# First mixer: the subtraction of the softmax maximum moves from POOL's program into DVE's, and the K low parts get new places there

## The chip, the cores and the metric

One core of one Trainium2 chip runs the whole program. The metric is device time in microseconds (us), the median of the runs shown; every run is one execution of the same program. Five engines work beside each other, each through its own list of instructions in order: PE (TensorE, matrix products), DVE (VectorE), ACT (ScalarE), POOL (GpSimd) and SP (SyncE, which only issues transfers). They meet through semaphores: an instruction adds to one when it is done, another engine waits until it has reached a count, and everything behind that wait on the waiting engine waits too.

## The reference, cut to what matters

The network has four layers, each a mixer with a residual, then a gated feed-forward part of four experts. The change lies in the mixer of layer 0, windowed attention with a relative position bias:

```
xw = windows of 8 x 8 positions            # L = 64 positions a window, C = 96 channels
q, k, v = xw @ w_qkv.T + b_qkv             # 12 heads of 8 channels
attn = einsum('nhld,nhmd->nhlm', q, k) * scale + bias
attn = softmax(attn, axis=-1)
out = einsum('nhlm,nhmd->nlhd', attn, v) @ w_proj.T + b_proj
```

The softmax is computed as exp(z - max z). Its division is not done on the 64 columns: a column of ones beside V gives the sum of the row, and the result of the product with V is divided by it.

## The kernel before, in words

x has 4 images of 96 x 32 x 32. They are cut into 8 chunks of 512 positions; a chunk is 8 windows, taken as four pairs p = 0..3. One pair stands on 128 partitions (two windows of 64 positions), and its scores are 128 x 768 numbers: 12 heads by 64 columns. All names below begin with `l0_`.

The work of one pair goes round four engines:

1. PE computes the scores (`scores`, L849 and L850) into two PSUM banks that all pairs share.
2. DVE scales them and adds the bias into SBUF (`softmax`, L970), which frees the banks, and takes the maximum of each head's row (L973).
3. POOL subtracts the maximum in place (`subtract`, L980).
4. ACT takes the exponential in place (`exp_scalar`, L1120).
5. PE turns the six 128 x 128 blocks (`turn`, L859), ACT copies them out of PSUM (`take_turned`, L1126), PE multiplies with V (`values`, L870).
6. DVE divides by the sums (`average`, L993 reciprocals and L1000 products), PE turns the result (`result`, L883), ACT copies it out (`take_result`, L1138).

After the four pairs of a chunk come the projection (`project`, L888), its evacuation by ACT (L1143), the turn back (L479) and the residual (`add_update`, L485 on DVE).

Beside this, the next chunk c+1 is made ready. PE computes its K in three groups g = 0, 1, 2 into two PSUM banks in turn (`k_tensor`, L798 to L800). ACT copies a group out at reduced precision (`take_k`, L1108), DVE computes what the copy lost (`k_low`, L1018), and only this frees the bank: group 2 waits for the low part of group 0, and V (`v_tensor`, L823), which uses the bank of group 1, waits for the low part of group 1. POOL then spreads each group of K over the heads with a mask (`mask_keys`, L1204), which also waits for the group's low part. DVE takes V out of PSUM (`take_values`, L1012). Q follows in the same way (`q_tensor`; `take_q`, L1115; `q_low`, L1027). The chunk after that, c+2, is normalised by DVE (`norm_stats` and `norm_rstd`, L415 to L430 and L392 to L400; `norm_apply`, L440), turned by PE (`turn_chunk`, L471), taken out by ACT twice, once as it is and once at reduced precision (`take_chunk`, L1099 and L1101), and POOL subtracts the two for a low part (`split_chunk`, L1210).

The order of each engine's instructions is written out by hand in `l0_tensor`, `l0_vector`, `l0_scalar` and `l0_pool`; there is no planner. In one pass of the body over chunk c, DVE does: softmax(c,1), the statistics of c+2, softmax(c,2), average(c-1,3), K low parts 0, 1 and 2 of c+1, V of c+1, softmax(c,3), average(c,0), Q low parts 0 and 1, the normalisation of c+2, Q low part 2, average(c,1), softmax(c+1,0), the residual of c-1, average(c,2). POOL does: subtract(c,2), the three masks of c+1, subtract(c,3), subtract(c+1,0), subtract(c+1,1), the split of c+2. ACT takes, for each pair, the turned block of one pair and then the exponential of the next. PE, in the part that matters, does: turn(c,0), scores(c,2), values(c-1,3), result(c-1,2), K groups 0, 1, 2, V, turn(c,1), scores(c,3). Two bodies stand before and behind a loop of two passes; in the last two chunks parts of the preparation fall away and work for later layers is put in their places: `late_taps` and `late_splits` (L777, L783 to L786) on DVE, and on POOL the clearing of two buffers (L1241), which waits until the scores of the last pair are there.

The wait that the change touches, in POOL's program:

```
pool.wait_ge(s.l0_soft, i + 1)
pool.tensor_tensor(z3, z3, rsum[...] spread over 64 columns, ALU.subtract).then_inc(s.l0_sub, 1)
```

Of the kernel before, what the change touches and what calls it, by code (L numbers as in the profile page):

```python
# [19 lines left out]
ALU = mybir.AluOpType  # L20
# [5 lines left out]
P = 128  # L26
# [6 lines left out]
WS, NH, HD = 8, 12, 8  # L33
WL = WS * WS
NG, GH = 3, 4
# [43 lines left out]
def need(engine, sem, count):  # L79

    if not (isinstance(count, int) and count <= 0):
        engine.wait_ge(sem, count)


def metaformer_kernel(nc, d, out):
    ctx = ExitStack()
    with ctx:
# [3 lines left out]
        def sem(name):  # L91
            return ctx.enter_context(nc.semaphore(name))
# [34 lines left out]
        def view(shape, at=None, of=arena, size=ARENA):  # L127
            n = 1
            for m in shape[1:]:
                n *= m  # L130
            at = top[0] if at is None else at
            top[0] = at + n
            assert top[0] <= size, top[0]
            v = of[0:shape[0], at:at + n]
            if len(shape) == 2:
                return v
            names = [chr(97 + i) for i in range(len(shape) - 1)]
            return v.rearrange(f"p ({' '.join(names)}) -> p {' '.join(names)}",
                               **{n: m for n, m in zip(names, shape[1:])})
# [5 lines left out]
        sbuf_s = view([P, 2, NH * WL])  # L145
# [5 lines left out]
        rsum = view([P, 2, NH])  # L151
# [94 lines left out]
        class s:  # L246
# [64 lines left out]
            l0_kst = sem("l0_kst")  # L311
            l0_s_ready = sem("l0_s_ready")
            l0_s_used = sem("l0_s_used")
            l0_sub = sem("l0_sub")
            l0_exp = sem("l0_exp")
            l0_pt_ready = sem("l0_pt_ready")
            l0_pt_evac = sem("l0_pt_evac")
            l0_pv_ready = sem("l0_pv_ready")
# [76 lines left out]
        def newton_step(st, v, y, t1, t2):  # L395

            dve = st.engine
            st.link(dve.tensor_tensor(t1, y, y, ALU.mult))
            st.link(dve.scalar_tensor_tensor(out=t2, in0=t1, scalar=-0.5, in1=v, op0=ALU.mult, op1=ALU.mult))
            st.link(dve.scalar_tensor_tensor(out=y, in0=t2, scalar=1.5, in1=y, op0=ALU.add, op1=ALU.mult))  # L400
# [21 lines left out]
        def norm_rstd(st, eps, count=TPC, parts=range(4)):  # L422

            dve = st.engine
            v, y, t1, t2 = (nwt[:, i, 0:count] for i in range(4))
            for part in parts:
                if part:
                    newton_step(st, v, y, t1, t2)
                else:
                    st.link(dve.tensor_scalar(v, meanvar[:, 0:count, 1], eps, None, ALU.add))  # L430
                    newton_start(st, v, y, t1)
# [530 lines left out]
        def l0_softmax(dve, c, p):  # L962

            i = 4 * c + p
            dve.wait_ge(s.l0_s_ready, i + 1)
            need(dve, s.l0_pt_ready, i - 1)
            z = sbuf_s[:, p % 2, :]
            z3 = z.rearrange("q (h m) -> q h m", m=WL)
            sc = PS[:, 2:4, :].rearrange("q a b -> q (a b)")[:, 0:NH * WL]
            dve.scalar_tensor_tensor(out=z, in0=sc, scalar=SCALE, in1=bias.rearrange("q h m -> q (h m)"),  # L970
                                     op0=ALU.mult, op1=ALU.add).then_inc(s.l0_s_used, 1)
            dve.wait_ge(s.l0_s_used, i + 1)
            dve.tensor_reduce(rsum[:, p % 2, :], z3, AX.X, ALU.max).then_inc(s.l0_soft, 1)  # L973

        def l0_subtract(pool, c, p):

            i = 4 * c + p
            pool.wait_ge(s.l0_soft, i + 1)
            z3 = sbuf_s[:, p % 2, :].rearrange("q (h m) -> q h m", m=WL)
            pool.tensor_tensor(z3, z3, rsum[:, p % 2, :].unsqueeze(2).to_broadcast((P, NH, WL)), ALU.subtract  # L980
                               ).then_inc(s.l0_sub, 1)

        def l0_average(dve, c, p):

# [30 lines left out]
        def l0_k_low(dve, c, g):  # L1015

            dve.wait_ge(s.l0_qk_evac, 6 * c + g + 1)
            dve.tensor_tensor(krh[64:P, g, :], PS[64:P, g % 2, 0:4 * WL], krh[64:P, g, :].bitcast(F32), ALU.subtract  # L1018
                              ).then_inc(s.l0_qk_low, 1)
# [10 lines left out]
        def l0_vector(dve):  # L1030
            def body(b, first, last):
                for j in range(2):
                    c, tail, more, ahead = 2 * b + j, not (first and j == 0), not (last and j), not last
                    st = Steps(dve, s.prep_steps, PREP_STEPS, c + 2)
                    l0_softmax(dve, c, 1)
                    if last and j:
                        ffn_first_low(dve, 0)
                    if ahead:
                        norm_stats(st, c + 2, c + 2)
                        norm_rstd(st, 1e-6)  # L1040
                    l0_softmax(dve, c, 2)
                    if tail:
                        l0_average(dve, c - 1, 3)
                    if more:
                        for g in range(NG):
                            l0_k_low(dve, c + 1, g)
                        l0_take_values(dve, c + 1, 1 - j)
                    else:
                        late = Steps(dve, s.late_steps, 0, 0)
                        late_taps(late)  # L1050
                    l0_softmax(dve, c, 3)
                    l0_average(dve, c, 0)
                    if more:
                        l0_q_low(dve, c + 1, 0)
                        l0_q_low(dve, c + 1, 1)
                    else:
                        late_splits(late)
                    if ahead:
                        for part in range(2):
                            norm_apply(st, c + 2, c + 2, j, part)  # L1060
                        st.close()
                    if more:
                        l0_q_low(dve, c + 1, 2)
                    l0_average(dve, c, 1)
                    if more:
                        l0_softmax(dve, c + 1, 0)
                    if tail:
                        add_update(dve, c - 1, c - 1, TR)
                    if last and not j:
                        ffn_first_norm(dve, 0)  # L1070
                    l0_average(dve, c, 2)

            norm_chunk(dve, 0, 0, 0, 1e-6, 0)
            bias_vector(dve)
            for g in range(NG):
                l0_k_low(dve, 0, g)
            l0_take_values(dve, 0, 0)
            for g in range(NG):
                l0_q_low(dve, 0, g)
            norm_chunk(dve, 1, 1, 1, 1e-6, 1)  # L1080
            setup_vector2(dve)
            dve.wait_ge(s.bias_ready, 16 * 2 * NH)
            l0_softmax(dve, 0, 0)
            body(0, True, False)
            with dve.Fori(1, B - 1) as b:
                body(b, False, False)
            body(B - 1, False, True)
            l0_average(dve, NCH - 1, 3)
            add_update(dve, NCH - 1, NCH - 1, TR)
# [122 lines left out]
        def l0_pool(pool):  # L1212
            def body(b, first, last):
                for j in range(2):
                    c, more, ahead = 2 * b + j, not (last and j), not last
                    l0_subtract(pool, c, 2)
                    if more:
                        for g in range(NG):
                            l0_mask_keys(pool, c + 1, 1 - j, g)
                    l0_subtract(pool, c, 3)  # L1220
                    if more:
                        l0_subtract(pool, c + 1, 0)
                        l0_subtract(pool, c + 1, 1)
                    if ahead:
                        l0_split_chunk(pool, c + 2, j)

            l0_split_chunk(pool, 0, 0)
            for g in range(NG):
                l0_mask_keys(pool, 0, 0, g)
            l0_split_chunk(pool, 1, 1)  # L1230
            split_low(pool, 0)
            l0_subtract(pool, 0, 0)
            l0_subtract(pool, 0, 1)
            body(0, True, False)
            with pool.Fori(1, B - 1) as b:
                body(b, False, False)
            body(B - 1, False, True)

            pool.wait_ge(s.l0_s_ready, 4 * NCH)
            for i, pad in enumerate((padh, padl)):  # L1240
                pool.memset(pad.bitcast(F32), 0.0).then_inc(s.pads_zero, 1)  # L1241
                pool.wait_ge(s.pads_zero, i + 1)
# [346 lines left out]
        def ffn_first_low(dve, l):  # L1589
            ffn_take_low(dve, l, 0)  # L1590
# [595 lines left out]
```

## Time and profile before

| what | value |
|---|---|
| median of 3 runs | 1468.78 us (1466.56 to 1476.24) |
| the profiled execution | 1468.95 us, its span 1467.2 us, mean granted TensorE clock 0.834 |
| PE busy over the span | 1142.9 us, 78% |
| DVE busy | 1119.5 us, 76% |
| ACT busy | 802.5 us, 55% |
| POOL busy | 221.1 us, 15% |

The first mixer's pairs run from about 76 to 318 us of the span: the first L970 begins at 76.0, the last residual of the mixer at 318.46. The profile's TensorE clock is given as a share of full speed: 1.00 is 2.4 GHz, 0.50 is 1.2 GHz, and a stretch in between is a mixture of the two. Times in rows are counted from the start of the span, and the bracket at the end of a timeline row is how long the engine sat idle before it and what ended that.

### The profile page before, as it was taken

What the parts mean: (1) busy time and instruction counts of PE and PEld (TensorE: products, weight loads), DVE (VectorE), ACT (ScalarE), POOL (GpSimd) and SP (SyncE); (2) the same over time, 40 slices, a digit from 0 to 9 for tenths busy, and PEclk for the clock granted to TensorE, in tenths of its full rate; (3) what the DMA queues carried; (4) which work ended last, traced back from release to release, by engine and by line L of the source; (5) the groups of instructions that cost most, each with busy time, mean ns of one, the idle gap of its engine ahead of it and who ended that gap; (6) DMA issues with size and microseconds to landing.
All of it is one profiled execution on the core that took longest, in us unless ns stands there. A gap on an engine that the chain in (4) does not pass through costs nothing.

```text
span 1467.2 us, 18540 instructions
## 1 busy us (share of the span) xinstructions
PE 1142.9 (78%) x5466; PEld 850.4 (58%) x5466; DVE 1119.5 (76%) x3278; ACT 802.5 (55%) x1319; POOL 221.1 (15%) x146
## 2 busy tenths in 40 slices
PE   4678788788999656999988899997263545299998
PEld 2377778776777444677766667774132322167776
DVE  6576776758788675888854678877999999878775
ACT  0233343437888413788851478887143333268887
POOL 3343443410000100000010000004131406000000
PEclk9777786859999855999999999998565656589999
DMA  4210000000000100000010000000000000000000
GB/s 99 11 33 1 1 0 0 1 1 1 1 1 1 33 1 1 1 0 1 1 33 1 1 1 1 1 1 1 0 1 0 0 1 0 0 1 12 11 7 17
DMA packets 15194, 10.16 MB, mean 7 GB/s; under 512 B 12267, under 2 KB 13852, under 8 KB 15108
## 3 DMA queue, kind: packets, MB, share of 16 engines
q1 hardware_dynamic: 15108, 9.12, 3.1%
q8 instruction: 41, 0.67, 0.2%
q14 instruction: 45, 0.37, 0.1%
HBM read 7.15 MB, written 1.57 MB: 6 GB/s over the span
## 4 chain that ended last, share of the span: by engine, by line
PE 43%; DVE 32%; issue 16%; ACT 6%; POOL 2%; DVEq 0%; DMA 0%; ACTq 0%; POOLq 0%; SPq 0%
PE PS L490 5%; PE PS L492 4%; PE PS L491 4%; PE PS L1386 4%; PE PS L1389 4%; PE PS L1387 4%; DVE arena_r L1375 3%; PE PS L1349 3%; DVE stage L440 2%; ACT PS L1365 2%; PE PS L471 2%; PE PS L870 1%; DVE T L1403 1%; ACT oc L1335 1%; DVE stats L415 1%
## 5 line engine op out<-in xcount | busy, mean ns | idle before, releaser
L1375 DVE TENSOR_TENSOR arena_r<-PS,arena_r 128x512 fp32r<-128x512 f32 x384 | 259.4, 686 | 92.9 <-ACT arena_r L1370 89.6
L1365 ACT ACTIVATE PS<-PS,b 128x512 f32<-128x512 f32 x384 | 252.7, 658 | 106.1 <-PE PS L492 96.6
L1370 ACT ACTIVATE arena_r<-PS 128x512 fp32r<-128x512 f32 x384 | 229.3, 597 | 12.2
L1386 PE MATMUL PS<-arena_r,w2h 128*96 128x512 f32 x384 | 153.4, 399 | 0.0
L1389 PE MATMUL PS<-arena_r,w2h 128*96 128x512 f32 x384 | 151.9, 395 | 0.0
L1387 PE MATMUL PS<-arena_r,w2l 128*96 128x512 f32 x384 | 151.7, 395 | 0.0
L1403 DVE SCALAR_TENSOR_TENSOR T<-PS,gout,T 128x96 f32<-128x96 f32 x480 | 118.7, 310 | 36.2 <-PE PS L1349 34.9
L596 POOL TENSOR_TENSOR w1l<-arena,w1h 96x1536 fp32r<-96x1536 f32 x4 | 13.7, 3436 | 682.8 <-ACT w2h L590 682.8
L471 PE MATMUL PS<-ident,stage 128*96 128x128 f32 x256 | 50.0, 330 | 62.1 <-DVE stage L440 41.2
L490 PE MATMUL PS<-xh,w1h 96*128 96x512 f32 x192 | 86.1, 448 | 15.1 <-DVE arena_r L1375 15.1
L1335 ACT ACTIVATE oc<-PS,b 96x512 f32<-96x512 f32 x128 | 86.4, 675 | 8.1 <-PE PS L1389 8.1
L490 PE MATMUL PS<-arena_r,w1h 96*128 96x512 f32 x192 | 82.0, 427 | 8.1 <-DVE arena_r L1375 8.1
L479 PE MATMUL PS<-ident,oc 96*128 96x96 f32 x128 | 23.4, 325 | 78.0 <-DVE T L485 47.6
L440 DVE TENSOR_SCALAR stage<-T,meanvar,nwt 128x96 f32<-128x96 f32 (+1 forms) x256 | 78.1, 367 | 3.0 <-DVE stage L440 1.4
L1387 PEld LDWEIGHTS PS<-arena_r,w2l 128*96 128x96 f32 x384 | 63.2, 164 | 27.3
L1349 PEld LDWEIGHTS PS<-ident,oc 96*128 96x128 f32 x512 | 48.5, 140 | 52.2 <-ACT oc L1335 48.9
L492 PE MATMUL PS<-xl,w1h 96*128 96x512 f32 x192 | 78.5, 409 | 0.0
L491 PE MATMUL PS<-xh,w1l 96*128 96x512 f32 x192 | 78.5, 409 | 0.0
L1389 PEld LDWEIGHTS PS<-arena_r,w2h 128*96 128x96 f32 x384 | 62.3, 162 | 27.6
L492 PE MATMUL PS<-arena_r,w1h 96*128 96x512 f32 x192 | 75.8, 395 | 0.0
L1349 PE MATMUL PS<-ident,oc 96*128 96x96 f32 x512 | 69.2, 258 | 8.2 <-ACT oc L1335 5.3
L491 PE MATMUL PS<-arena_r,w1l 96*128 96x512 f32 x192 | 75.1, 391 | 0.0
(299 smaller groups left out, 2665.5 us busy)
## 6 DMA issues: line engine op xcount, KB each, us to landing
arena<-in_L_ffn_w_dram SPq DMA_DIRECT2D x8, 576.0 KB, 5.6
arena<-in_x_dram SPq DMA_DIRECT2D x4, 384.0 KB, 5.5
out_dram<-arena SPq DMA_DIRECT2D x8, 192.0 KB, 2.0
arena<-arena SPq DMA_DIRECT2D x24, 16.0 KB, 2.9
arena<-in_L_conv_conv_w_dram SPq DMA_DIRECT2D x1, 324.0 KB, 3.1
arena<-in_L_conv_w_qkv_dram SPq DMA_DIRECT2D x1, 108.0 KB
w1raw<-in_L_conv_w_qkv_dram SPq DMA_DIRECT2D x1, 108.0 KB, 2.4
arena<-in_L_ffn_b_dram SPq DMA_DIRECT2D x4, 6.0 KB
```

The source lines that it names most:

```text
L440: ins = dve.tensor_scalar(stage[:, slot, t:t + 1, :], tile(c, t), meanvar[:, first + t, 0:1], nwt[:, 1, first + t:first + t + 1], ALU.subt ...
L490: pe.matmul(o, wh, ah, start=True, stop=False)
L491: pe.matmul(o, wl, ah, start=False, stop=False)
L492: return pe.matmul(o, wh, al, start=False, stop=True)
L1349: ins = pe.transpose(PS[:, YT, t * C:(t + 1) * C], oc[:, e % 2, t * P:(t + 1) * P], ident[0:C, 0:C])
L1365: act.activation(PS[:, k % 3, :], PS[:, k % 3, :], ACT.Gelu, bias=b1[:, l, k:k + 1]).then_inc(s.gelu_done, 1)
L1370: act.activation(hidh[:, k % (DEPTH + 1), :], PS[:, k % 3, :], ACT.Copy).then_inc(s.hi_done, 1)
L1375: engine.tensor_tensor(hidl[:, kk, :], PS[:, k % 3, :], hidh[:, kk, :].bitcast(F32), ALU.subtract).then_inc(s.lo_done, 1)
L1386: pe.matmul(o, w2h[:, k, :], hidh[:, kk, :], start=(j == 0), stop=False)
L1387: pe.matmul(o, w2l[:, k, :], hidh[:, kk, :], start=False, stop=False)
L1389: pe.matmul(o, w2h[:, k, :], hidl[:, kk, :], start=False, stop=(j == KPE - 1)).then_inc(s.w2_done, 1)
L1403: ins = dve.scalar_tensor_tensor(out=hstage[:, 0, t:t + 1, :] if leaves else tile(c, t), in0=PS[:, YT:YT + 1, t * C:(t + 1) * C], scalar=g ...
```

## The change

The subtraction leaves POOL's program and stands in DVE's, in `l0_softmax`, directly behind the maximum, on which it waits. The function `l0_subtract` and its six calls in `l0_pool` go; POOL keeps the masks, the splits and the clearing. ACT's program is the same: one exponential a pair, waiting for the same semaphore, which DVE now raises. In `l0_vector` the three K low parts of c+1, which stood together behind average(c-1,3), are spread: part 0 ahead of softmax(c,2), part 1 behind it, part 2 behind average(c-1,3), where V follows as before.

```
             dve.tensor_reduce(rsum[:, p % 2, :], z3, AX.X, ALU.max).then_inc(s.l0_soft, 1)
-
-        def l0_subtract(pool, c, p):
-
-            i = 4 * c + p
-            pool.wait_ge(s.l0_soft, i + 1)
-            z3 = sbuf_s[:, p % 2, :].rearrange("q (h m) -> q h m", m=WL)
-            pool.tensor_tensor(z3, z3, rsum[:, p % 2, :].unsqueeze(2).to_broadcast((P, NH, WL)), ALU.subtract
-                               ).then_inc(s.l0_sub, 1)
+            dve.wait_ge(s.l0_soft, i + 1)
+            dve.tensor_tensor(z3, z3, rsum[:, p % 2, :].unsqueeze(2).to_broadcast((P, NH, WL)), ALU.subtract
+                              ).then_inc(s.l0_sub, 1)
...
+                    if more:
+                        l0_k_low(dve, c + 1, 0)
                     l0_softmax(dve, c, 2)
+                    if more:
+                        l0_k_low(dve, c + 1, 1)
                     if tail:
                         l0_average(dve, c - 1, 3)
                     if more:
-                        for g in range(NG):
-                            l0_k_low(dve, c + 1, g)
+                        l0_k_low(dve, c + 1, 2)
                         l0_take_values(dve, c + 1, 1 - j)
...
-                    l0_subtract(pool, c, 2)
                     if more:
                         for g in range(NG):
                             l0_mask_keys(pool, c + 1, 1 - j, g)
-                    l0_subtract(pool, c, 3)
-                    if more:
-                        l0_subtract(pool, c + 1, 0)
-                        l0_subtract(pool, c + 1, 1)
                     if ahead:
                         l0_split_chunk(pool, c + 2, j)
...
-            l0_subtract(pool, 0, 0)
-            l0_subtract(pool, 0, 1)
```

Two semaphores also change places in the list of declarations, which changes no instruction.

## Rows read from the trace of the kernel before

**Rows 1.** Stretches from softmax(c,1) to softmax(c+1,1), c = 1 to 5.
```profile
core 0: us, PE busy (x) PEld busy (x) DVE busy (x) ACT busy (x) POOL busy (x), PEclk, DMA share, GB/s
105.30:139.50 34.20, 29.95 (x158) 28.34 (x159) 21.75 (x61) 12.08 (x23) 12.73 (x8) 0.65 0.00 1
139.50:168.69 29.19, 22.27 (x153) 20.40 (x150) 21.68 (x60) 11.71 (x23) 12.72 (x8) 0.82 0.00 1
168.69:197.18 28.49, 22.45 (x154) 20.77 (x154) 21.52 (x61) 11.96 (x24) 12.73 (x8) 0.82 0.00 1
197.18:224.73 27.55, 22.05 (x154) 20.51 (x154) 21.51 (x60) 11.99 (x24) 12.73 (x8) 0.88 0.00 0
224.73:259.08 34.35, 29.48 (x155) 27.92 (x155) 21.70 (x60) 12.14 (x25) 12.73 (x8) 0.65 0.00 0
```

**Rows 2.** DVE's waits in chunk 4: us, times, longest.
```profile
DVE arena_r L1018 <- ACT arena_r L1108: 1.4, 1, 1.4
DVE arena_r L1027 <- ACT arena_r L1115: 1.0, 1, 1.0
DVE arena L993 <- PE PS L870: 0.9, 1, 0.9
DVE arena L1012 <- PE PS L823: 0.8, 1, 0.8
DVE arena L970 <- PE PS L850: 0.7, 2, 0.4
```

**Rows 3.** ACT's waits for POOL, 75 to 318 us.
```profile
ACT arena L1120 <- POOL arena L980: 30.1, 13, 12.0
```

**Rows 4.** Timeline, PE and DVE, chunk 4 (start us, us, engine).
```profile
207.42 0.38 PE L798 MATMUL PS<-xh,arena_r 97*128 97x256 f32 x1 [3.55 <-DVE arena_r L1018]
...
208.49 1.86 PE L823 MATMUL PS<-arena 97*128 97x96 f32 x8
...
212.28 0.96 DVE L970 SCALAR_TENSOR_TENSOR arena<-PS,arena 128x768 f32<-128x768 f32 x1 [0.44 <-PE PS L850]
```

**Rows 5.** Timeline, DVE: softmax(4,0), softmax(4,1) and the statistics.
```profile
192.71 0.96 DVE L970 SCALAR_TENSOR_TENSOR arena<-PS,arena 128x768 f32<-128x768 f32 x1 [0.27 <-PE PS L850]
...
197.18 0.96 DVE L970 SCALAR_TENSOR_TENSOR arena<-PS,arena 128x768 f32<-128x768 f32 x1
198.17 0.95 DVE L973 TENSOR_REDUCE arena<-arena 128x12 f32<-128x768 f32 x1
199.04 0.73 DVE L415 BATCH_NORM_STATS2 stats<-T 128x6 f32 x4
...
200.22 0.48 DVE L430 TENSOR_SCALAR nwt<-meanvar 128x4 f32<-128x4 f32 x1
200.74 1.19 DVE L392 TENSOR_SCALAR nwt<-nwt 128x4 int32<-128x4 int32 x1
201.96 0.17 DVE L393 TENSOR_SCALAR nwt<-nwt 128x4 int32<-128x4 int32 x1
```

**Rows 6.** Timeline, POOL: subtract(4,0), subtract(4,1), split, masks.
```profile
194.73 1.47 POOL L980 TENSOR_TENSOR arena<-arena 128x768 f32<-128x768 f32 x1 [6.60 <-DVE arena L973]
199.20 1.47 POOL L980 TENSOR_TENSOR arena<-arena 128x768 f32<-128x768 f32 x1 [3.00 <-DVE arena L973]
200.63 1.27 POOL L1210 TENSOR_TENSOR xl<-arena,xh 96x512 fp32r<-96x512 f32 x1
...
207.58 5.66 POOL L1204 TENSOR_TENSOR arena_r<-arena_r,arena 128x1024 fp32r<-128x1024 f32 x3
```

**Rows 7.** Timeline, ACT: last high part of chunk 5.
```profile
199.23 0.39 ACT L1101 ACTIVATE xh<-PS 96x256 fp32r<-96x256 f32 x1
```

**Rows 8.** Timeline, layer 3: DVE beside POOL.
```profile
1005.45 3.12 DVE L1958 SCALAR_TENSOR_TENSOR arena<-arena,v3b 96x1024 f32<-96x1024 f32 x1
...
1005.50 2.00 POOL L2092 TENSOR_TENSOR arena<-arena 96x1024 f32<-96x1024 f32 x1 [2.58 <-DVE arena L1956]
```

**Rows 9.** DVE's groups, 1047 to 1053 us.
```profile
L2053 DVE SCALAR_TENSOR_TENSOR arena<-arena 96x1024 f32<-96x1024 f32 x1 | 1.2, 1223 | 0.0
```

**Rows 10.** Timeline, chunk 7: DVE, POOL.
```profile
298.72 2.48 DVE L783 CAST w9h<-arena 96x864 fp32r<-96x864 f32 x1
...
298.73 4.45 POOL L1241 MEMSET arena_r<- 96x2312 f32 x2
```

More of the change, by code:

```diff
@@ L313, in metaformer_kernel @@
             l0_s_used = sem("l0_s_used")
+            l0_exp = sem("l0_exp")
             l0_sub = sem("l0_sub")
-            l0_exp = sem("l0_exp")
             l0_pt_ready = sem("l0_pt_ready")
```

## The prediction

> **What bounds the kernel now.** I began with the stretches, one for each chunk of the first mixer. The reader is to see two kinds of chunk. In chunks 2, 3 and 4 the period is 29.19, 28.49 and 27.55 us, PE is busy 22 us and DVE 21.5, and neither is full; the granted clock is 0.82 to 0.88. In chunks 1 and 5 the period is 34.20 and 34.35, the clock 0.65, and PE alone is busy for 29.95 and 29.48 us [rows 1]. So two limits take turns: a ring of DVE, PE and ACT in which each waits a little for the others, and PE itself when its clock stays at 1.2 GHz.
>
> Then the waits inside the fastest chunk, 4. DVE waits 4.8 us in five places [rows 2], so it is occupied for 27.55 - 4.8 = 22.75 us, gaps between instructions included. PE has one large wait: 3.55 us ahead of K group 2, for the K low part 0, which stands in DVE's list behind the statistics, softmax(4,2) and average(3,3). V follows 1.07 us after that wait, and softmax(4,3) 3.79 us after V's start [rows 4]. This is the wait that ends last.
>
> Last, what POOL's subtraction holds up: ACT waited for it 13 times of 32 and 30.1 us in all, 12.0 of it once [rows 3], at the very start, where the wait is really for the setup. POOL is late seldom, but while it works it stops something else. L430 took 0.48 us from 200.22 to 200.70 and L392 took 1.19 from 200.74 to 201.93 [rows 5]; POOL's subtract(4,1) ends at 200.67 and its split at 201.90 [rows 6]. L393, on the same four columns, takes 0.17 [rows 5]. Both DVE instructions end as POOL's do: they were held.
>
> **The change, part by part.**
>
> *Four subtractions a chunk onto DVE.* No row shows this operation on DVE. The nearest is L970, the same 128 x 768 with two inputs, 0.96 us; with the wait on the step before it, the next begins 0.99 after it [rows 5]. I take 0.99. Below, 0.95 (L973, one input); above, 1.47, what POOL takes [rows 6], or 1.92 a chunk more. Four make +3.96 a chunk. POOL's 4 x 1.47 goes, which buys nothing by itself.
>
> *The statistics run free.* With POOL's subtraction gone and its split not queued behind it, L430 and L392 lose 0.31 and 1.02 us: -1.33 a chunk.
>
> *The split against the new subtraction.* Two SBUF inputs on DVE beside a POOL operation exclude each other here: in layer 3, DVE's L1958 began 0.05 us ahead of POOL's L2092 and took 3.12 us [rows 8], where the same kind alone takes 1.22 [rows 9]; 3.12 - 1.22 = 1.90 is nearly POOL's 2.00. The new subtraction has two SBUF inputs as well. When do they meet? The last high part ends at 199.23 + 0.39 = 199.62 [rows 7], on a chain through subtract(4,0), which ends at 194.73 + 1.47 = 196.20 [rows 6]. On DVE it would end at 192.71 + 2 x 0.99 + 0.96 = 195.65, so the split could start 0.55 earlier, at about 199.1. The subtraction of softmax(4,1) would start at 197.18 + 1.98 = 199.16. That is a tie. If POOL is first, DVE loses nearly 1.25; if DVE is first, POOL's split shifts and meets L430 again for about 0.17. No row decides; I take the middle, +0.7. The Trainium skill (SBUF — State Buffer, section "SBUF: two separate sides") says that such operations take an exclusive lock for the whole instruction and that the first to start gets it. The exclusion is what the trace shows; that DVE lost with a recorded lead of 0.05 us differs from the first-come part, so within a tie the trace speaks for POOL.
>
> DVE's occupied time is then 22.75 + 3.96 - 1.33 + 0.7 = 26.1 us.
>
> *K low parts.* Part 0 now stands ahead of softmax(c,2). Behind its wait are queued softmax(c,2) and all the rest of DVE's list; ACT's copy of group 0 has been ready for long in chunk 4 (DVE found parts 0 and 1 without a wait), so I cost it at nothing; if that cover is gone, at most the 1.4 us for which DVE now waits for group 2 [rows 2]. PE's wait for group 2 nearly vanishes, but V now waits for part 1, which comes 0.99 + 0.99 + 0.87 + 0.43 = 3.3 us after part 0, while group 2 fills 1.07 of it: PE stands 2.2 us there. What is late next is V. From V to softmax(c,3) remain 3.79 us [rows 4], in which DVE has average(c-1,3), part 2 and V's copies, about 2.9 us; so a wait of some 0.9 stays. With small ones I leave 1.0 of the 4.8: the period is 27.1 us.
>
> *ACT and POOL.* ACT's list is unchanged. POOL's masks start when a low part is there: mask 0 takes 5.66 / 3 = 1.89 us [rows 6] and is over within 0.1 of the start of the next subtraction (1.98 behind); masks 1 and 2 fall beside operations that read PSUM. Cost nothing; if it is late, up to 1.89.
>
> *Ends.* At the start ACT's first exponential comes 1.47 - 0.96 = 0.5 earlier. In chunk 7 the clearing on POOL holds two conversions on DVE: 4.45 us from 298.73, and L783 takes 2.48 beside it [rows 10]. It no longer queues behind subtract(7,3), and will start some 3 us earlier, where it meets other DVE work (late_taps). I take 0, between -2 and +3. Chunks 0 and 6 I leave.
>
> *The sum.* Chunks 2 to 4: 2.1 + 1.4 + 0.45 = 3.95. Chunks 1 and 5 are PE's: its K stall goes from 3.55 to about 3.0, so 0.5 each, 1.0. Start 0.5. In all 5.45 off the profiled execution's 1468.95, which is 0.2 above the median of the runs shown: 1463.5, forecast **1463 us**.
>
> **The rivals.**
>
> *A, the clock.* In chunks 1 and 5 PE ran at 1.2 GHz for long after an idle stretch. If the shorter idle stretches keep the clock up, these chunks fall to 27.1 too: 7.1 + 7.25 = 14.35 in place of 1.0, 1450 us. For it: the 3.55 us stall breaks in two. Against: 2.2 us of idle stay, at the same place, and chunk 4 kept 0.88 with the stall.
>
> *B, the lock takes the gain.* Where the subtraction loses each tie, against the split (1.25) and against a mask (1.89), DVE has 22.75 + 3.96 - 1.33 + 1.25 + 1.89 = 28.5, with 1.0 of waits 29.5: chunks 2 to 4 get 0.3, 1.0 and 2.0 longer, the other gains go: 1468.95 + 3.3, so 1472. For it: POOL won the tie in rows 8. Against: POOL is idle in most of the places where a subtraction now stands.
>
> *C, slower.* PE now stops ahead of V in every chunk behind softmax(c,2) and its subtraction, also where DVE is not late. If this keeps the clock at 1.2 GHz, chunks 2 to 4 become like chunk 5: (34.3 - 29.19) + (34.3 - 28.49) + (34.3 - 27.55) = 17.7, less 0.5 at the start: 1486. It decides as soon as all three go; two give about 1479. Against: today's stall is longer and does this in two chunks of five.
>
> *D, it does not do what it says.* If the waits do not close because they follow from PE and ACT alone, 3.96 - 1.33 = 2.63 is added to each of chunks 2 to 4: 1477.
>
> **How the numbers follow.** Forecast 0.46, with a range of its own of 1456 to 1471 from the ends of the lock (0.17 to 1.25), of the last chunk, and of the waits left (0.5 to 1.5); A 0.20; B 0.12; C 0.12; D 0.08; the 0.02 left lies beyond them. One per cent, 14.7 us, is about what a measurement tells from no change: faster is below 1454, slower above 1483.5. Faster: A and a corner of the forecast, 0.24. Slower: C and what is beyond, 0.14. Within: 0.62. The range goes from 1448, just below A, to 1480, above D and the half case of C; C itself and a part of A are left out.
>
> **What would show it.** DVE's L980 successor at 0.95 to 0.96 us where alone, about 2.2 where the lock held it; L430 and L392 at 0.17; PE's wait for group 2 under 1 us and a new one of about 2 us ahead of V (L823); chunks 2 to 4 near 27.1 us with DVE busy some 24 us. It would be wrong if chunks 1 and 5 changed by many us (then the clock decided), or if the new wait ahead of V were over 3 us.

## The result, and the profile of the changed kernel

The changed kernel takes **1500.88 us** (median of 4 runs, 1498.07 to 1502.27), the kernel before 1468.01 beside it: a ratio of **1.0223 [1.0198, 1.0248]**. It is 33 us slower where 5 less were forecast, and lies outside the range of 1448 to 1480 us. The profiled execution took 1501.54 us, its span 1499.4, against 1468.95 and 1467.2.

Nearly all of it lies in the first mixer: its last residual starts at 350.05 us in place of 318.46, 31.6 later, and the span is 32.2 longer. By the stretches from softmax(c,1) to softmax(c+1,1):

| us | start | c = 0 | 1 | 2 | 3 | 4 | 5 | 6 | end |
|---|---|---|---|---|---|---|---|---|---|
| before | 78.80 | 26.50 | 34.20 | 29.19 | 28.49 | 27.55 | 34.35 | 28.19 | 31.19 |
| after | 77.43 | 33.00 | 30.44 | 34.54 | 34.31 | 34.08 | 34.15 | 36.76 | 35.34 |

The stretches of the changed kernel, c = 0 to 5, answer to [rows 1]; behind them stand two pieces of c = 3 and 4. The columns are the same: the stretch and its length, busy time (and count) of PE, PEld, DVE, ACT and POOL, granted clock, DMA share, GB/s.

```profile
77.43:110.43 33.00, 27.27 (x136) 26.06 (x137) 22.84 (x60) 10.39 (x17) 5.69 (x3) 0.60 0.04 8
110.43:140.87 30.44, 24.41 (x153) 22.45 (x151) 24.71 (x65) 11.86 (x23) 6.97 (x4) 0.78 0.00 1
140.87:175.41 34.54, 29.14 (x158) 27.10 (x157) 25.15 (x64) 11.75 (x23) 6.97 (x4) 0.65 0.01 1
175.41:209.72 34.31, 28.93 (x156) 26.67 (x154) 24.91 (x64) 11.81 (x23) 6.97 (x4) 0.65 0.00 1
209.72:243.80 34.08, 28.88 (x155) 26.75 (x155) 24.83 (x64) 11.86 (x23) 6.97 (x4) 0.65 0.00 0
243.80:277.95 34.15, 28.74 (x156) 26.66 (x155) 24.93 (x64) 11.81 (x23) 6.96 (x4) 0.65 0.00 0
206.60:216.80 10.20, 7.28 (x60) 6.45 (x58) 8.87 (x31) 4.80 (x12) 1.27 (x1) 0.99 0.00 0
216.90:240.70 23.80, 21.63 (x96) 20.15 (x97) 15.74 (x34) 6.94 (x12) 5.70 (x3) 0.50 0.00 0
```

In chunks 2 to 5 the period locks to about 34.2 us with a clock of 0.65, the picture that chunks 1 and 5 gave before. The two pieces show how the 0.65 is made: 10.2 us at 2.4 GHz, then 23.8 at 1.2 GHz. In the second piece PE is busy for 21.63 us, DVE for 15.74: PE alone sets the time there. DVE, which now has 24.8 to 25.2 us of work a chunk, would have had room in 34.

PE's two large waits in the mixer, 75 to 345 us (total, times, longest), and the places of chunk 4 on PE's timeline (start, duration; the bracket is the idle time ahead of the row and what ended it):

```profile
PE PS L798 <- DVE arena_r L1013: 15.2, 7, 3.1
PE PS L823 <- DVE arena_r L1013: 13.8, 7, 2.5
```

```profile
217.29 0.58 PE L798 MATMUL PS<-xh,arena_r 97*128 97x256 f32 x1 [2.77 <-DVE arena_r L1013]
...
220.72 2.02 PE L823 MATMUL PS<-arena 97*128 97x96 f32 x8 [1.78 <-DVE arena_r L1013]
...
225.10 2.61 PE L870 MATMUL PS<-arena 128*128 128x36 f32 x12
...
241.26 1.42 PE L870 MATMUL PS<-arena 128*128 128x36 f32 x12
```

L1013 is the K low part (L1018 before). In chunks 1 to 5 PE stops twice, 2.50 to 3.08 us ahead of K group 2 and 1.8 ahead of V, where chunk 4 stopped once, for 3.55 [rows 4]; in chunks 0 and 6 it stands 0.60 and 0.55 us ahead of group 2 and 2.45 ahead of V. Twelve products with V take 2.61 us in the low stretch and 1.42 when the clock is back. From 220.72 to 240.7 PE has no stop at all, and the clock still stays low.

How long that lasts varies without a change of the program. In the kernel before, the stretches behind the stop of chunk 4 (two rows) and of chunk 5 (the last):

```profile
207.40:214.00 6.60, 6.58 (x44) 6.58 (x45) 3.84 (x8) 2.20 (x4) 5.84 (x4) 0.74 0.00 0
214.00:224.70 10.70, 9.07 (x71) 7.85 (x70) 8.26 (x23) 5.80 (x10) 2.94 (x2) 1.00 0.00 0
...
234.90:258.50 23.60, 23.11 (x113) 21.73 (x113) 11.82 (x29) 7.86 (x13) 8.83 (x6) 0.57 0.00 0
```

After a stop of 3.55 us in chunk 4 the clock was full again within 7 us; after one of 3.48 in chunk 5 it was not for most of 23.6 us. The changed kernel gets the second outcome in chunks 0 and 2 to 6.

DVE's and POOL's own times, chunk 4, answer to [rows 5, 6]:

```profile
211.70 1.49 DVE L975 TENSOR_TENSOR arena<-arena 128x768 f32<-128x768 f32 x1
...
214.29 0.17 DVE L430 TENSOR_SCALAR nwt<-meanvar 128x4 f32<-128x4 f32 x1
214.50 0.17 DVE L392 TENSOR_SCALAR nwt<-nwt 128x4 int32<-128x4 int32 x1
...
219.25 0.96 DVE L975 TENSOR_TENSOR arena<-arena 128x768 f32<-128x768 f32 x1
```

```profile
211.11 1.27 POOL L1208 TENSOR_TENSOR xl<-arena,xh 96x512 fp32r<-96x512 f32 x1 [20.81 <-ACT xh L1099]
```

The subtraction takes 0.96 us alone (26 of 32) and longer in the one place a chunk where POOL's split stands beside it: 1.44 to 1.83 in six chunks. L430 and L392 are down to 0.17. The costs on DVE came about as forecast; the time went elsewhere.

### The profile page after: what moved, and what is told of

The parts are those of the page before. It is cut to its first block, busy times and chain, and to the rows that moved or that the text cites. A ratio compares the mean times of both kernels' runs of the same rounds, so it can differ in the third digit from the quotient of the medians.

```text
span 1499.4 us, 18526 instructions
## 1 busy us (share of the span) xinstructions
PE 1164.6 (78%) x5466; PEld 870.2 (58%) x5466; DVE 1146.0 (76%) x3310; ACT 801.4 (53%) x1319; POOL 174.4 (12%) x114
## 4 chain that ended last, share of the span: by engine, by line
PE 49%; DVE 34%; issue 10%; ACT 6%; DVEq 1%; DMA 0%; ACTq 0%; SPq 0%
PE PS L490 5%; PE PS L492 4%; PE PS L491 4%; PE PS L1377 4%; PE PS L1380 4%; PE PS L1378 4%; PE PS L870 3%; PE PS L1340 3%; DVE arena_r L1366 3%; DVE stage L440 2%; ACT PS L1356 2%; PE PS L859 2%; PE PS L471 2%; DVE stats L415 2%; PE PS L1599 1%
```

## The experiments

**First question: which part of the change makes the stops, and do they matter?** Theory 1: the new places of K's low parts. Theory 2: the load of the subtractions on DVE.

*e1, the subtraction on DVE, K's low parts together as before.* Edit to the changed kernel:

```
-                    if more:
-                        l0_k_low(dve, c + 1, 0)
                     l0_softmax(dve, c, 2)
-                    if more:
-                        l0_k_low(dve, c + 1, 1)
                     if tail:
                         l0_average(dve, c - 1, 3)
                     if more:
-                        l0_k_low(dve, c + 1, 2)
+                        for g in range(NG):
+                            l0_k_low(dve, c + 1, g)
```

> The subtraction on DVE, the three K low parts back together behind average(c-1,3). Theory 1 (the places of the K low parts do it: PE stops twice, ahead of group 2 and ahead of V, and its clock then stays at 1.2 GHz for about 24 us of each chunk): the second stop is gone, the first is some 4.5 us; the chunks fall back to 28 to 30 us where the clock comes back soon, 1465 to 1480 us. Theory 2 (the load does it: four more subtractions of 0.96 us on DVE make PE wait longer, wherever the low parts stand): no better than the changed kernel, 1495 to 1510 us.

Measured: 1489.35 us, 1.0143 [1.0097, 1.0189]. Chunk 2, and PE's wait for group 2 in the mixer:

```profile
139.32:170.33 31.01, 22.12 (x155) 20.21 (x154) 24.82 (x65) 11.74 (x23) 6.92 (x4) 0.83 0.01 2
```

```profile
PE PS L798 <- DVE arena_r L1013: 36.4, 7, 7.1
```

The chunks are evenly 30 to 32 us (33.6 in chunk 6), at a clock of 0.83 in chunks 2 and 3. PE stops once, for 5.2 us on average, since the three low parts stand behind two lengthened softmaxes. The time lies between the two expectations: with the subtraction on DVE the old places do better than the new ones here, but the time of before does not come back. So the move of the subtraction is slower with the old places too, by a longer ring and not by a lower clock.

*e2, the other half: the subtraction on POOL, K's low parts spread.* The `l0_vector` part of the diff alone, on the kernel before.

> The subtraction stays on POOL, only the K low parts get their new places. Theory 1: V waits behind softmax(c,2) here too (by 0.99 + 0.87 + 0.43 = 2.3 us after part 0 instead of 3.3), so the clock stays low as in the changed kernel and the time is 1485 to 1500 us. Theory 2: DVE has less to do and PE stops less than before, 1455 to 1470 us.

Measured: 1463.94 us, 0.9972 [0.9945, 1.0000]; chunk 2, and PE's wait for V:

```profile
129.77:157.15 27.38, 23.47 (x154) 21.74 (x154) 21.77 (x61) 11.80 (x24) 12.72 (x8) 0.81 0.01 1
```

```profile
PE PS L823 <- DVE arena_r L1018: 8.2, 7, 1.5
```

The places alone cost nothing: theory 1 falls as the sole cause. The stop ahead of group 2 is nearly gone (1.9 us in all over four), and V's is 1.2 us. Chunks 0 to 4 run at 26.1 to 27.8. This is what the prediction had expected of the places; with the subtraction on DVE it does not come about.

*e3, parts 0 and 1 both ahead of softmax(c,2), on the changed kernel.* The second `l0_k_low` moves up one line.

> The subtraction on DVE, K low parts 0 and 1 both ahead of softmax(c,2), part 2 behind average(c-1,3). PE then has one stop of about 3 us ahead of group 2 and none ahead of V. Theory 1: group 2, V, the turn and the scores follow one another without a gap and the clock comes back soon: 1455 to 1470 us. Theory 2: as the changed kernel less a little, 1490 to 1500 us.

Measured: 1481.28 us, 1.0111 [1.0070, 1.0151]; chunks 3 and 4:

```profile
167.08:196.05 28.97, 22.98 (x156) 20.93 (x157) 26.39 (x65) 11.73 (x23) 6.96 (x4) 0.88 0.00 1
196.05:226.90 30.85, 26.91 (x158) 24.86 (x157) 25.50 (x64) 12.29 (x23) 7.75 (x4) 0.72 0.00 0
```

PE's stop ahead of V is gone, group 2's stays (14.2 us in all), and 19.6 of the 33 us come back, a time between the two expectations again. The clock lies between the two pictures, 0.72 to 0.88 (29.60, 28.97, 31.07, 28.97, 30.85, 30.59, 35.34 us for c = 0 to 6). PE's products with V (L870) now wait for averages instead: 21.5 us in twelve places, against 7.7 in two in the changed kernel.

*e4, the changed kernel with PE kept at work in both stops.* Products whose result nobody reads, into the bank of the turned blocks once ACT has emptied it: 8 ahead of the wait for group 2, 6 ahead of V's. DVE's, ACT's and POOL's programs are untouched.

```
+        def l0_fill(pe, c, slot, count):
+            pe.wait_ge(s.l0_pt_evac, 4 * c - 3)
+            for _ in range(count):
+                pe.matmul(PS[:, 4, 0:CHUNK], weight(wkh, 0, 0), xh[:, slot, :], start=True, stop=True)
...
+                    if fill:
+                        l0_fill(pe, c, slot, fill)
                     pe.wait_ge(s.l0_qk_low, 6 * c + 1)
```

> The changed kernel with idle products put into PE's list, whose result nobody reads: 8 of 128 x 512 ahead of the wait for group 2 and 6 ahead of the wait for V (0.21 us each at 2.4 GHz, 0.43 at 1.2). If PE's low clock is the whole of the loss, it stays at 2.4 GHz in most chunks, which then take what DVE and the waits give, about 27 us: 1450 to 1468 us. If DVE's longer list is the loss and the low clock only its companion, the clock rises and the time stays at 1490 us or more.

Measured: 1465.4 us, 0.9996 [0.9972, 1.0021]; chunks 1 to 4:

```profile
105.04:132.04 27.00, 22.58 (x167) 19.59 (x165) 24.63 (x64) 11.88 (x23) 6.99 (x4) 1.00 0.01 2
132.04:159.52 27.48, 22.86 (x169) 19.84 (x168) 24.99 (x64) 11.77 (x23) 6.97 (x4) 1.00 0.00 1
159.52:187.21 27.69, 23.13 (x170) 20.16 (x171) 25.11 (x64) 11.76 (x23) 6.97 (x4) 1.00 0.00 1
187.21:216.35 29.14, 27.03 (x169) 24.30 (x168) 25.11 (x65) 12.20 (x23) 6.99 (x4) 0.82 0.00 0
```

This is the decisive run. Work was only added, and 35 us came back. The clock is 1.00 in chunks 1 to 3, and the period is 27.0 to 27.7, which is the 27.1 of the prediction's sum; DVE is now full, with some 1 us of waits a chunk. So the loss of the changed kernel is the clock, and what brings it down are for the most part the two stops. They are not all that can: in chunk 4 of e4 it still falls, for some 10 us from 187.9, where PE's longest idle time just before was 0.55 us (up to 187.03).

**Second question: what does the kernel before lose by its clock, and what are the lock and the end worth?**

*e5, the kernel before with 12 such products ahead of group 2.*

> The kernel before with 12 idle products of 128 x 512 in PE's list ahead of its wait for K group 2, and nothing else. If PE's stop there is what lets its clock fall, chunks 1 and 5 (34.20 and 34.35 us) come to 27.5 to 28.5 and the others stay: 1450 to 1458 us. If the clock falls for another reason, it still falls in two chunks or so: 1465 to 1472 us.

Measured: 1447.75 us, 0.9873 [0.9791, 0.9956]; chunks 1 and 2, and the slower chunk 6:

```profile
103.33:130.84 27.51, 24.17 (x164) 21.66 (x162) 21.51 (x61) 11.77 (x23) 12.74 (x8) 0.88 0.00 1
130.84:156.71 25.87, 23.29 (x166) 21.16 (x166) 21.52 (x60) 12.04 (x24) 12.71 (x8) 0.93 0.01 2
...
234.78:266.62 31.84, 25.23 (x176) 22.89 (x176) 22.45 (x73) 12.63 (x26) 12.79 (x8) 0.86 0.01 2
```

The kernel before loses by the same thing, about 1.3%, and more widely than expected: chunks 2 to 4 get shorter too, not only 1 and 5. Its own ring, with PE kept at work, takes 25.9 us and not the 27.55 that its fastest chunk showed; the 27.1 should have been set against that.

*e6, the subtraction on POOL, K spread, 4 products ahead of V and 6 ahead of the next chunk's turn.*

> The subtraction on POOL, K low parts spread as in the change, 4 idle products ahead of V's wait and 6 ahead of the next chunk's turn, where PE waits 1.4 us. If the low clock is all that K low parts' new places leave, chunks take 25.5 to 27 us at 2.4 GHz: 1446 to 1457 us. If DVE, ACT and POOL set the period whatever the clock, about as without the products: 1460 to 1466 us.

Measured: 1459.22 us, 0.9946 [0.9914, 0.9978]; chunks 4 and 5:

```profile
186.65:213.77 27.12, 24.71 (x165) 22.14 (x164) 21.76 (x61) 11.77 (x24) 12.72 (x8) 0.87 0.00 0
213.77:239.27 25.50, 21.92 (x165) 19.21 (x164) 22.50 (x61) 11.76 (x24) 12.69 (x8) 1.00 0.00 0
```

The time lies between the two expectations. Only chunk 5 held the full clock, and it is the shortest chunk of any run here. These fillings do not cover the stops as e5's do, so the run does not tell what the spread order is worth at a full clock; that is left open.

*e7, e4 with POOL's split held back until the subtraction beside it is over.* One more wait in POOL's program:

```
                     if ahead:
+                        pool.wait_ge(s.l0_sub, 4 * c + 6)
                         l0_split_chunk(pool, c + 2, j)
```

> The changed kernel with the idle products (8 and 6), and POOL's split waits for the subtraction of softmax(c+1,1), so that the two no longer meet. If the lock is paid on the path, the subtraction goes from about 1.5 us to 0.96 six times: 2 to 4 us under the filled kernel's 1465.4, so 1461 to 1463 us. If the split then holds the statistics instead, no change: 1464 to 1467 us.

Measured: 1464.35 us, 0.9972 [0.9933, 1.0011]. The subtraction beside the split in chunk 2 of e4 (first) and of e7 (second), with what it does to L430:

```profile
134.02 1.82 DVE L985 TENSOR_TENSOR arena<-arena 128x768 f32<-128x768 f32 x1
```

```profile
134.58 0.96 DVE L985 TENSOR_TENSOR arena<-arena 128x768 f32<-128x768 f32 x1
...
136.64 0.27 DVE L430 TENSOR_SCALAR nwt<-meanvar 128x4 f32<-128x4 f32 x1
```

The lock goes and the time stays, 1464.35 beside 1465.4 with intervals that overlap. What the lock takes, 0.87 us a chunk on average in e4 and 0.64 in the changed kernel, is real on DVE. In e7 the split then holds L430 instead, which takes 0.27 to 0.35 us for 0.17 in chunks 1 to 5. No gain from removing the lock can be measured.

*e8, the changed kernel with the clearing on POOL held back until the last subtraction.* One wait, `pool.wait_ge(s.l0_sub, 4 * NCH)`, ahead of it. The nine taps of `late_taps` on DVE (shortest/median/longest in ns, first and last start in us) in the changed kernel, then in e8:

```profile
L777 DVE TENSOR_SCALAR arena<-arena,dww x9: 250/268/2111, 322.1 to 327.0; 96x96 f32<-96x96 f32 x9
```

```profile
L777 DVE TENSOR_SCALAR arena<-arena,dww x9: 259/260/270, 319.8 to 321.2; 96x96 f32<-96x96 f32 x9
```

> The changed kernel, but POOL's clearing of the two buffers waits for the last subtraction, as it did before. If the clearing's new place is dear (late_taps take 5.14 us beside it, PE stands 6.67 us behind), it is 2 to 4 us faster than the changed kernel: 1496 to 1499 us. If the clearing only holds the conversions in place of the taps, no change: 1499 to 1503 us.

Measured: 1497.83 us, 1.0195 [1.0112, 1.0278]. In the trace the stretch behind softmax(7,1) falls from 35.34 to 31.92 us, close to the 31.19 of before. The medians differ by 3.0 us in the same direction, but the intervals overlap widely: the size fits, the time does not settle it.

**Third question: does K together do better with the clock up, is there more to gain, and which of the two stops does it?**

*e9, e1 with 24 products ahead of group 2.*

> The subtraction on DVE, K low parts together as before, 24 idle products ahead of the wait for group 2 (its stop was about 7 us). With the clock up, DVE's longer list alone is left: chunks 1 to 5 of 27 to 28 us as in the filled change, 1460 to 1470 us. If the 7 us stop itself is the loss and not the clock behind it, chunks stay near 31 us: 1480 to 1490 us.

Measured: 1476.02 us, 1.0056 [1.0029, 1.0082]; chunk 2:

```profile
135.82:165.59 29.77, 26.57 (x179) 23.44 (x178) 24.80 (x65) 11.76 (x23) 6.92 (x4) 0.94 0.00 1
```

The time lies between the two expectations. At a clock of 0.94 the chunk still takes 29.8 us, 2.3 more than e4's. With the subtraction on DVE the new places of K are the better ones, as the change had them, provided the clock is up; without filling they are the worse ones, 1500.88 against 1489.35.

*e10, e5 with 5 products more ahead of each chunk's turn, and 20 in chunk 6.*

> The filled kernel before (12 ahead of group 2) with 5 more ahead of each next chunk's turn and 20 in chunk 6, where PE stands 4.6 us for the first turn of the feed-forward part. If the idle stretch in chunk 6 is what keeps the clock low to the end of the mixer, chunks 6 and 7 lose 4 to 8 us: 1440 to 1445 us. If the wait in chunk 6 is DVE's and not the clock's, 1446 to 1450 us.

Measured: **1446.2 us**, 0.9837 [0.9812, 0.9862], the lowest median here, some 1.6% under the kernel before; chunks 4 and 6:

```profile
181.16:207.02 25.86, 23.14 (x172) 20.37 (x171) 21.51 (x61) 11.79 (x24) 12.69 (x8) 1.00 0.00 0
...
233.26:263.55 30.29, 27.58 (x197) 24.37 (x196) 22.45 (x73) 13.41 (x27) 12.79 (x8) 1.00 0.00 1
```

The clock is 0.93 to 1.00 in chunks 1 to 6, and the periods hardly move against e5 (25.62 to 26.34 in chunks 0 to 5), but for chunk 1, from 27.51 to 25.76; chunk 6 falls from 31.84 to 30.29. What is left there is not the clock. The step in time from e5 is too small to be told apart.

*e11 and e12, the changed kernel with only one of its stops filled: 8 products ahead of group 2 (e11), 6 ahead of V (e12).*

> The changed kernel with the 8 idle products ahead of group 2 only; V's wait stays empty. If the stop ahead of V keeps the clock low by itself, chunks stay near 34 us: 1490 to 1500 us. If the first stop does it, about as with both filled: 1464 to 1472 us.

Measured e11: 1498.43 us, 1.0204 [1.0166, 1.0241]; the profiled execution, 1490.96, is the fastest of its four, so that its trace shows the kernel better than its median. Chunk 4, and the wait for V that is left:

```profile
195.16:229.72 34.56, 31.64 (x166) 29.55 (x165) 25.20 (x65) 12.20 (x23) 6.97 (x4) 0.65 0.00 0
```

```profile
PE PS L833 <- DVE arena_r L1023: 12.8, 6, 2.5
```

> The changed kernel with the 6 idle products ahead of V only; the wait for group 2 stays empty. If the first stop makes the clock fall, but the filled stretch to V lets it come back early, 1470 to 1485 us; if V's stop is the one that matters, 1464 to 1472 us; if any of the two stops is enough, 1490 to 1500 us.

Measured e12: 1484.01 us, 1.0100 [1.0057, 1.0143]; chunk 2 and chunk 5:

```profile
141.28:175.62 34.34, 30.73 (x161) 28.41 (x159) 24.76 (x65) 11.86 (x23) 6.98 (x4) 0.65 0.00 1
234.10:261.35 27.25, 23.64 (x161) 21.01 (x162) 24.11 (x64) 12.09 (x23) 7.49 (x4) 0.88 0.00 0
```

Filling group 2's stop alone gives back nothing that can be measured: with V's stop of 2.1 us left, chunks of 34 us still come (34.56 and 34.20 in chunks 4 and 5). Filling V's alone gives back half, 16.9 of 33 us, and such chunks come too (35.06 and 34.34 in chunks 1 and 2). The 34.34 of chunk 2 follows group 2's stop, 2.72 us up to 148.79. The 35.06 of chunk 1 follows neither: there the clock fell behind 1.41 us of idle time ahead of a pair's scores, up to 98.32, and stood at 0.50 from 97.6 to 137.9, though PE was busy for 39.22 of these 40.30 us. So the filled stretch to V does not by itself bring the clock back early, as the expectation had it. Either stop can bring the clock down; with both filled it is up in most chunks.

The runs side by side, in us; the number of unread products differs from kernel to kernel:

| subtraction, K low parts | plain | stops filled |
|---|---|---|
| POOL, together (before) | 1468.01 | 1447.75 (e5) |
| POOL, spread | 1463.94 (e2) | 1459.22 (e6) |
| DVE, together | 1489.35 (e1) | 1476.02 (e9) |
| DVE, spread (the change) | 1500.88 | 1465.4 (e4) |

Two costs come out of it. What the change costs with the stops filled: e4 against e5, 0.9996 against 0.9873, some 1.2% or 18 us, known only to about 0.9% because of e5's interval. In the traces the mixer's last residual starts at 311.24 in e4 and 297.80 in e5, 13.4 us later: 7.4 in chunks 1 to 5 and 2.1 in chunk 0, mostly DVE's load, and 4.2 behind softmax(7,1), less 0.3 elsewhere. The 4.2 are not the load: in the changed kernel the place of the clearing alone makes 3.4 us there, by e8's trace. And what filling gives back, the clock: 35 us in the changed kernel (1500.88 against 1465.4), 20 in the kernel before. The change pays the 18 us and 15 more of the clock.

## Why the prediction was wrong, point by point

**The step that failed** is the comparison of the new period with the old ones: "Chunks 2 to 4: 2.1 + 1.4 + 0.45 = 3.95", with chunks 1 and 5 at a low clock as before. It took over each chunk's granted clock from the kernel before and moved only the ring. But the clock was not a property of the chunk. With PE's stops filled it rose in both kernels (e4, e5), and the change had put two stops into each of these chunks: the term of 3.95 us gained came out as 17.7 lost. At a full clock 27.1 is right in size (27.00, 27.48 and 27.69 in e4), though the wait left in chunk 2 there is 0.8 us of Q's low part for ACT's copy and not one around V. But the kernel before then takes 25.9 (e5): the true sign of the ring's term is a loss of over 1 us a chunk.

**"PE's wait for group 2 nearly vanishes"** missed: 3.08, 2.86 and 2.77 us remain in chunks 2 to 4, where 3.69, 2.79 and 3.55 stood before. In chunk 4 PE goes on 217.29 - 209.72 = 7.57 us behind softmax(4,1), where it was 207.42 - 197.18 = 10.24 [rows 1, 4]; that end moved as the working had it, 2.67 earlier. But PE also reaches the wait earlier: 4.80 us behind softmax(4,1) against 6.69 before (the same numbers less the idle times 2.77 and 3.55). The working moved only one end of the wait. The cost given to part 0's place, nothing or at most 1.4, looked at ACT's copy and not at when PE arrives. So the K stall of chunks 1 and 5, put at 3.55 going to about 3.0, went to 2.50 + 1.78 = 4.28 and 2.86 + 1.78 = 4.64.

**Rival C** named the mechanism and one of its two places, and gave it 0.12: PE's stop ahead of V keeps the clock low, and chunks 2 to 4 become like chunk 5. The other place is group 2's stop, as chunk 2 of e12 shows. Its term for those was 17.7; measured 5.35 + 5.82 + 6.53 = 17.7. Its argument against, that the longer stall of before did this in two chunks of five only, was wrong: two stops, of 2.50 to 3.08 and 1.8 us, do it in more chunks than one of 3.55, and in chunk 0 V's of 2.45 does it nearly alone (clock 0.60). And its total of 1486 was too low for leaving out chunk 0 (+6.5), chunk 6 (+8.6) and the end (+4.15). Chunk 1 gave back 3.8, chunk 5 0.2, the start 1.37.

**The costs on DVE** held. The subtraction was put at 0.99 with its wait; it takes 0.96, and in chunk 4 the next instruction starts 0.99 later (219.25 to 220.24). The statistics lost 0.31 and 1.02. The lock was put at +0.7, and the six held subtractions average +0.64 (1.44 to 1.83 us each, under the 2.2 that was named as a sign); but e7, which removes it, gains nothing that can be measured. DVE's busy time in chunk 4 rose from 21.51 to 24.83, about what 3.83 - 1.33 + 0.64 gives. V's stop was put at 2.2 and is 1.97 on average. Of the signs that the prediction named, these came about while the time went the other way; the wait for group 2 and the 27.1 us did not. Its signs of being wrong were too narrow: of chunks 1 and 5 only chunk 1 changed, by 3.8 us and for the better, and the wait ahead of V stayed under 3 us (at most 2.45), while chunks 2 to 4 carried the loss.

**The end** was put at 0, between -2 and +3. The clearing now starts at 322.65, under the taps, which take 5.14 us in place of 9 x 0.26 = 2.34; the two conversions that it held before [rows 10] are free. PE then stands 6.67 us once. The stretch is 4.15 longer, 1.15 beyond the bound, and e8's trace gives 3.4 of it back.

**Rival A**, that the clock goes up, is what e4 had to make by hand. **B** did not occur: the masks held no subtraction. **D** described in kind what DVE's load costs at a full clock; it gave 2.63 us a chunk, and e4 against e5 shows 7.4 over five chunks, 1.5 each.

What stays open is why the clock comes back 7 us after one stop and 20 after a like one, as in chunks 4 and 5 of the kernel before. The length of the stop does not settle it: in chunk 2 of e1 PE stood 6.99 us, went on at 151.11, and the clock was full again by 158; in e12 it took 40 us behind a stop of 1.41. No run here separates what does, and none puts unread products where PE does not stop.

## What to carry to other kernels

Where PE is the second limit beside a ring of engines, read the granted clock by stretch and what PE did ahead of its fall before you carry a period over: a change on another engine that moves or splits PE's stops changes what PE's own work costs. Work out both ends of a wait, when it is released and when the waiter gets there. And as a test, put unread products into the stops: if the time falls though work was added, it was the clock, and what is left is the ring that the change has to be judged by.

## What the runs showed of the hardware

The clock stayed at 1.2 GHz for 23.8 us, of which PE is shown busy for 21.63; the rest is the end of the first stop (to 217.29) and the second, up to 220.72. From there to 240.7 PE is busy without a gap: work did not bring the clock back at once. The Trainium skill (TensorE: Matmul & The Clock Gate, section "A second HAM failure mode: psum-queue depth-cycling") describes a kernel that goes round a set of PSUM banks, idles briefly between groups of products and so swings between the two clock levels. The trace agrees: both stops here are waits for a PSUM bank, and the period shown above has a piece at 0.99 and one at 0.50.

Unread products gained 1.3 to 1.6% on a kernel without any other change (1447.75 and 1446.2 us against 1468).

POOL's instruction held DVE's two-input subtraction (0.96 alone, 1.82 beside the split in e4), and the clearing, which has no input, held instructions of one input: a tap of 0.26 us took 2.11. The Trainium skill (SBUF — State Buffer, section "SBUF: two separate sides") lets the operation that starts first keep the shared port for its whole length. For the split that agrees: it begins at 211.11, the subtraction at 211.70, and the subtraction ends 0.81 us after the split, at 213.19 against 212.38.
